# Local attention on one core: the product with V goes tile by tile, and the moves of each tile signal their own semaphore

### What is the reference?

```python
def local_attention(q, k, v):
    b, h, n, d = q.shape              # 8, 16, 256, 64
    w = WINDOW                        # 32
    ...
    bk2, bv2 = (look(bk), look(bv))   # each window sees itself and the one before
    sim = jnp.einsum('bhwie,bhwje->bhwij', bq, bk2) * QK_SCALE
    sim = jnp.where(mask, -jnp.finfo(sim.dtype).max, sim)
    attn = jax.nn.softmax(sim, -1)
    out = jnp.einsum('bhwij,bhwje->bhwie', attn, bv2)
```

### Which lines change?

The nine moves are issued tile by tile, five of the first tile and then four of the second, and each tile has its own pair of semaphores. `weigh` runs all matmuls of the first tile and then all of the second, with a wait ahead of each tile; before, each pair of heads went through both tiles in turn. The flag that starts the accumulation is set for the first pair of heads alone. The copy into `pc` waits for both semaphores in place of one. The order of the steps in TensorE's body is as before.

```diff
--- before.py
+++ after.py
@@ -38,7 +38,7 @@
 TABLE_G = -0.5 * NORM_G ** 3
 NVEC = 9
 SLABS = 2 * NW + 1
-LANDED = 16 * SLABS
+LANDED = (16 * (NW + 1), 16 * NW)
 START = 32
 VLAG = 3
 AHEAD = 1
@@ -191,7 +191,7 @@
         g_k_mm g_k g_kz g_q_mm g_q g_x g_v_mm g_v g_s g_mx g_sub g_exp g_void g_pt g_pT g_o g_oT g_tok g_tokev g_num g_acc
         g_den g_att g_attT_mm g_attT g_y g_res
         split_hi split_lo xh_set xl_set s_qk s_v sq_set v_set ss_set over_set ssm_set ssl_set guess_set nw1_set nw2_set nw3_set rn_set t1_set t2_set add_set qn_set
-        tq_mm tk_mm qT_set kz_set s_mm mx_set sub_set exp_set sum_set inv_set pn_set pt_mm pc_set moved0 moved1 o_mm o_set
+        tq_mm tk_mm qT_set kz_set s_mm mx_set sub_set exp_set sum_set inv_set pn_set pt_mm pc_set moved0 moved1 moved2 moved3 o_mm o_set
         f_y f_x1 f_cen f_sq f_var f_ln f_rs f_rq f_xa f_u f_xm f_xn f_gm f_gev f_gelu f_am f_h f_y2 f_new
         o_t o_add""".split()
         S = {n: ctx.enter_context(nc.semaphore(n)) for n in names}
@@ -231,9 +231,9 @@
                 body(i, i % 2)
 
 
-        def moves_done(i, g, back):
-
-            return LANDED * (2 * i + (g - back) // 2 + 1)
+        def moves_done(i, g, back, t):
+
+            return LANDED[t] * (2 * i + (g - back) // 2 + 1)
 
         def gunit(b, c, back=0):
             return b + (c - back) // GU, (c - back) % GU
@@ -332,10 +332,11 @@
                 k = g % 2
                 sp.wait_ge(S["pc_set"], done(i, g))
                 wait(sp, "o_mm", done(i, g, 2))
-                moves = [(WIN, WIN, 0, 0, 0), (2 * WIN, WIN, 0, NW, P - WIN), (3 * WIN, WIN, 0, NW + 1, 0)]
-                moves += [(t * 2 * WIN, 2 * WIN, w, t * (NW + 1) + w, (w - 1) * WIN) for t in range(TT) for w in range(1, NW)]
-                for r, n, w, slab, d0 in moves:
-                    sp.dma_start(pT[d0:d0 + n, k, slab, :], pc[r:r + n, k, w, :]).then_inc(S[f"moved{k}"], 16)
+                firsts = [(WIN, WIN, 0, 0, 0), (2 * WIN, WIN, 0, NW, P - WIN)], [(3 * WIN, WIN, 0, NW + 1, 0)]
+                for t in range(TT):
+                    moves = firsts[t] + [(t * 2 * WIN, 2 * WIN, w, t * (NW + 1) + w, (w - 1) * WIN) for w in range(1, NW)]
+                    for r, n, w, slab, d0 in moves:
+                        sp.dma_start(pT[d0:d0 + n, k, slab, :], pc[r:r + n, k, w, :]).then_inc(S[f"moved{2 * t + k}"], 16)
 
             for i in range(ITERS):
                 l, b = i // B, i % B
@@ -669,7 +670,8 @@
                     return
                 k = g % 2
                 act.wait_ge(S["pt_mm"], done(i, g))
-                wait(act, f"moved{k}", moves_done(i, g, 2))
+                for t in range(TT):
+                    wait(act, f"moved{2 * t + k}", moves_done(i, g, 2, t))
                 act.activation(pc[:, k].rearrange("p w (h n) -> p h w n", h=HG),
                                PS[:, 6, :].rearrange("p (h w n) -> p h w n", h=HG, w=NW), ACT.Copy).then_inc(S["pc_set"], 1)
 
@@ -1214,18 +1216,18 @@
                 if not live(i):
                     return
                 k = g % 2
-                pe.wait_ge(S[f"moved{k}"], moves_done(i, g, 0))
                 later = done(i, g) + VLAG
                 pe.wait_ge(S["v_set"], min(later, NG * ITERS) if isinstance(i, int) else later)
                 wait(pe, "o_set", done(i, g, 1))
-                for a in range(PR):
-                    for t, q0, slabs in ((0, 0, slice(0, NW + 1)), (1, P, slice(NW + 1, SLABS))):
+                for t, q0, slabs in ((0, 0, slice(0, NW + 1)), (1, P, slice(NW + 1, SLABS))):
+                    pe.wait_ge(S[f"moved{2 * t + k}"], moves_done(i, g, 0, t))
+                    for a in range(PR):
                         for e in range(2):
                             h = 2 * a + e
                             n = (slabs.stop - slabs.start) * WIN
                             last = pe.matmul(PS[e * DH:(e + 1) * DH, 2, a * N + q0:a * N + q0 + n],
                                              v[:, p, g, t, h * DH:(h + 1) * DH], pT[:, k, slabs, h * WIN:(h + 1) * WIN],
-                                             start=(t == 0), stop=(t == 1), skip_group_check=True)
+                                             start=(t == 0 and a == 0), stop=(t == 1), skip_group_check=True)
                 last.then_inc(S["o_mm"], 1)
 
             def project_out(f, p, half):
```

### What does the profiler show before the change?

The page is one execution under the profiler, slowest core; times in us unless marked ns, Lnnn a source line. Parts: engine busy times, 40 slices in busy tenths (PEclk is TensorE's granted clock), DMA queues, the critical chain, the costliest instruction groups (busy, mean ns, idle before and its releaser), DMA issues.

```text
span 2098.9 us, 55481 instructions
## 1 busy us (share of the span) xinstructions
PE 1912.1 (91%) x18114; PEld 1501.2 (72%) x18114; DVE 1575.7 (75%) x2298; ACT 1583.1 (75%) x3135; POOL 1460.0 (70%) x2210
## 2 busy tenths in 40 slices
PE   3999996899999999999999999999999999999985
PEld 2777774677777777777777777777777777777763
DVE  4777774677787878787878787878787878787773
ACT  2666664687888888888888888888888888888873
POOL 2323224877787878787878787878787878787770
PEclk9999998999999999999999999999999999999999
DMA  4000000111111111111111111111111111111111
GB/s 95 5 8 4 8 5 5 27 35 33 38 31 46 42 36 32 36 32 45 43 34 33 34 40 47 31 36 31 46 41 37 30 37 30 47 40 37 31 33 35
DMA packets 153863, 69.99 MB, mean 33 GB/s; under 512 B 39604, under 2 KB 152770, under 8 KB 153794
## 3 DMA queue, kind: packets, MB, share of 16 engines
q1 hardware_dynamic: 153794, 69.17, 13.3%
HBM read 19.77 MB, written 1.05 MB: 10 GB/s over the span
## 4 chain that ended last, share of the span: by engine, by line
PE 40%; SPq 24%; DMA 9%; issue 5%; ACT 3%; DVE 0%; ACTq 0%; POOL 0%; DVEq 0%; POOLq 0%
SPq L338 24%; PE PS L1226 10%; DMA pT<-pc 9%; PE PS L1156 6%; PE PS L1184 6%; PE PS L1241 5%; PE PS L1200 4%; PE PS L1296 3%; PE PS L1169 3%; ACT pc L673 3%; PE PS L1255 1%; PE PS L1193 1%; PE PS L1210 1%; PE PS L1261 0%; ACT arena L648 0%
## 5 line engine op out<-in xcount | busy, mean ns | idle before, releaser
L497 POOL TENSOR_TENSOR arena<-arena,rn 128x512 f32<-128x512 f32 x384 | 392.9, 1045 | 29.1 <-POOL rn L485 9.3
L468 POOL TENSOR_TENSOR arena<-arena 128x512 f32<-128x512 f32 x192 | 245.5, 1278 | 103.5 <-DVE arena L896 103.5
L1226 PE MATMUL PS<-pT,arena 128*64 128x160 f32 (+1 forms) x3072 | 232.7, 294 | 87.0 <-DMA pT<-pc 87.0
L889 DVE TENSOR_TENSOR arena<-PS,rot 128x1024 f32<-128x1024 f32 x192 | 234.0, 1219 | 71.5 <-ACT arena L622 60.6
L1226 PEld LDWEIGHTS PS<-pT,arena 128*64 128x64 f32 x3072 | 187.1, 137 | 136.3 <-issue 69.0
L458 POOL TENSOR_TENSOR arena<-arena,rinv 128x512 f32<-128x512 f32 x192 | 200.8, 1046 | 101.3 <-DVE rinv L924 101.2
L1184 PE MATMUL PS<-ident,arena 128*128 128x128 f32 x1536 | 238.1, 278 | 28.6 <-ACT arena L648 16.8
L469 POOL TENSOR_TENSOR arena<-arena 128x512 f32<-128x512 f32 x192 | 247.2, 1287 | 0.0
L896 DVE TENSOR_TENSOR arena<-PS,rot 128x1024 f32<-128x1024 f32 x192 | 233.4, 1216 | 1.4
L1184 PEld LDWEIGHTS PS<-ident,arena 128*128 128x128 f32 x1536 | 175.4, 141 | 80.5 <-issue 45.5
L903 DVE TENSOR_REDUCE ss<-arena 128x16 f32<-128x1024 f32 x192 | 231.9, 1208 | 0.0
(11 more groups left out here) (147 smaller groups left out, 4719.2 us busy)
## 6 DMA issues: line engine op xcount, KB each, us to landing
pT<-pc SPq DMA_DIRECT2D x1152, 32.0 KB, 1.9
w_raw<-in_L_ffn_Wqkv SPq DMA_DIRECT2D x56, 192.0 KB, 2.6
pT<-pc SPq DMA_DIRECT2D x576, 16.0 KB, 1.8
wo<-in_L_ffn_Wo SPq DMA_DIRECT2D x6, 512.0 KB, 4.1
w<-in_L_ffn_W SPq DMA_DIRECT2D x6, 341.0 KB, 3.3
sk<-xT SPq DMA_DIRECT2D x2, 512.0 KB, 6.3
result<-x_tok SPq DMA_DIRECT2D x4, 256.0 KB, 2.8
x_tok<-in_L_attn_x SPq DMA_DIRECT2D x1, 896.0 KB, 5.5
```

The costliest lines, as they stand in the source:

```text
L468: pool.tensor_tensor(s4[:, :, 0:hd], s4[:, :, 0:hd], r4[:, :, hd:DH], ALU.add)
L497: pool.tensor_tensor(dst, src, norm.to_broadcast([P, TT, HG, DH]), ALU.mult).then_inc(S["qn_set"], 1)
L889: dve.tensor_tensor(t1[:, g % 2].rearrange("p (u h d) -> p u h d", u=4, h=HG), qk4, cos, ALU.mult).then_inc(S["t1_set"], 1)
L1226: last = pe.matmul(PS[e * DH:(e + 1) * DH, 2, a * N + q0:a * N + q0 + n], v[:, p, g, t, h * DH:(h + 1) * DH], pT[:, k, slabs, h * WIN:(h + ...
```

### What were the times without the change?

| | |
|---|---|
| time, median of 3 runs | 2102.27 us (2099.93 to 2104.52) |
| profiled execution: its time, its span | 2100.67 us, 2098.9 us |
| TensorE matmul busy | 1912.1 us (91%) |
| VectorE, ScalarE, GpSimd busy | 75%, 75%, 70% |
| chain that ended last | TensorE 40%, SyncE's issues at L338 24%, DMA from pc to pT 9% |
| mean granted TensorE clock | 0.991 |

### Faster or slower?

The kernel now needs 2.8% less time.

The median is 2044.78 us (2044.11 to 2045.15) against 2103.39 us before in the same comparison: a ratio of 0.9718, 95% interval 0.9694 to 0.9742. That is 2.8% or 58.6 us faster. The profiled execution took 2044.11 us with a span of 2042.3 us, 56.6 us less than the span before, at a mean granted clock of 0.987.

The account below looks back on a forecast made before the run. The prediction took TensorE to bound the kernel, with a cyclic detour over the copy, nine moves and product. Saving 0.5 us in each of 105 waits, 52 us, gave 2102 - 52 = 2050 us, range 2032 to 2088.

Parts of the forecast that it names:

- A cyclic detour over copy, nine moves and product: On TensorE's path: probabilities copied, nine moves issued in turn, then the product with V; TensorE waits 87.0 us in all.
- The first tile's matmuls, estimated at 0.67 us of 1.20, slide into the wait: In the product with V: 160 of 288 columns run before the last landing, leaving 0.53 us behind it; ceiling 70 us.
- 0.5 us in each of 105 waits, 52 us: TensorE's waits for the moves, in 105 of 192 products: each shortened by 0.5 us, 52 us in all.
- The five moves of the first tile land 2.6 us sooner: In the nine moves: the first tile needs only the first five, landing about 2.6 us sooner, before TensorE is free.
- ScalarE has only 0.90 us to give before it limits: ScalarE idled 0.90 us for the product's end; beyond that gain it would limit instead of TensorE's wait.
- The strongest way to the other side: In every product: the second wait drains TensorE's queue, 0.23 us each, 44 us, giving about 2146 us; slower had chance 0.11.

### Why was the prediction right?

The main cause of the 2.8% is that the first tile's matmuls of the product with V now run while the last of the nine moves are still under way. Before, where the product waited, all of it came behind the last landing and ended 1.24 us after it in one group of heads and 1.43 us in another; now it ends 0.70 us after it. TensorE's waits for these moves and the step's busy time together fell from 319.7 to 262.0 us, 57.7 us for 56.6 us of span. With the whole change but both waits put ahead of the product, the kernel took 2100.71 us, as before (ratio 0.9997, 0.9983 to 1.0011). So it is the place of the second wait alone that gains.

The Trainium skill, "DMA: Bandwidth & Descriptors", section "Rules for kernel authors", says to issue a DMA early, compute, and wait on its semaphore late. The runs agree: moving only the wait is worth 2100.71 - 2044.78 = 55.9 us.

- *A cyclic detour over copy, nine moves and product bounds the kernel.* Right: shortening one step of it shortened the kernel, and the share of SyncE's issues in the chain that ended last fell from 24% to 6%, and TensorE's rose from 40% to 68%.
- *The first tile's matmuls, estimated at 0.67 us of 1.20, slide into the wait, and 0.53 us are left behind the last landing.* Right in kind: with only half of them ahead of the second wait, the gain was 28.7 us, 49% of the change's 58.6, and the product ended 0.97 us after the last landing. The size was too large: in a product that pauses nowhere the second tile's matmuls begin 0.59 us after the first tile's (1007.75 against 1007.16 us in one product), and 0.70 us are left behind the landing.
- *0.5 us in each of 105 waits, 52 us, because some waits are shorter than 0.67 us and ScalarE limits.* The number is near, and partly by luck, since its reasons are not what set it. Measured to the end of the last product, 61.3 us were gained, 0.58 us a wait. Short waits hardly held it down: the waits were 0.24 to 3.60 us, 80 of the 105 between 0.55 and 0.80, and after the change TensorE's weight loads still stop for the second tile in 105 products, 37.7 us in all. The limit was the work: it took 0.54 us off the time behind the landing (1.24 to 0.70 us). In about 48 steps another 0.19 us came from a start 0.04 us after the landing in place of 0.23 us, which the prediction did not count; why it came late is not shown. Together these make some 66 us; where the 5 us above the 61.3 went was not followed. Some 4.7 us were lost again behind the last product, where the mean granted clock was 0.61 in place of 0.89; that was not foreseen either.
- *The five moves of the first tile land 2.6 us sooner, before TensorE is free.* Right, with room: the first tile usually landed 2.58 us ahead of the second, and with the old order of issue, in which the first tile's last move is sixth and not fifth, the kernel took 2045.08 us, no different.
- *ScalarE has only 0.90 us to give before it limits.* No sign that it limited: its waits for this product fell from 107.5 us to 44.5 us and did not vanish, and it has 2% of the chain that ended last.
- *The strongest way to the other side, a second wait that drains TensorE's queue in each product, 2146 us.* It did not happen. A product that waited for nothing takes 1.20 us with one wait and with two, where TensorE stops for the second tile its matmuls begin 0.04 us after the landing, and the kernel with both waits ahead of the product, which also has the second wait ahead of each copy, is not slower than before.

The start flag is set for the first pair alone because both pairs' sums are now open at once in one PSUM bank. The Trainium skill, "PSUM — Partial Sum Buffer", section "PSUM: the matmul accumulator", says that of two sums open at once in the same bank and the same quadrant of 32 partitions only one may begin with this flag: a second flagged matmul clears the state of the first sum, whose next matmul without the flag then overwrites it. No run here shows that.

### What carries over to other kernels?

Where an engine waits for a row of transfers that are issued one after another, look whether part of its work needs only the first of them: a semaphore for each part, and the work ordered so that all that needs the early part comes first, hides that work in the wait. The gain for each wait is at most the work that can go ahead, here 0.54 us a step, and cannot exceed the wait. It added up here, 61.3 us over 105 waits, because the end of the step lies on the chain that releases the next round; a kernel in which it does not was not run. To see what is left, look at the time from the last landing to the end of the step, and at the waits of the weight loads beside those of the matmuls. The order of the loops counts as much as the semaphores: with the same semaphores and half the work ahead of the wait, half the gain was there, and with both waits at the front none.

### What did the runs show of the hardware that was not expected?

A wait that is already satisfied in the middle of TensorE's stream of matmuls had no price in the trace: 1.20 us for the sixteen records with one wait and with two.

A pause inside a group of matmuls can hide in its busy time: the change's busy time of the product rose from 232.7 to 246.7 us with the same 3072 records, and its list of waits has 18 entries where the weight loads have 105, so the fall of the waits alone, 71.7 us, overstates the 56.6 us of span.

The clock at the end of the program differs between the kernels. Behind the last product the mean granted clock was 0.61 in the change and with the old order of issue, and the work there took 30.8 us in both; in the kernel before, with both waits ahead of the product and with half the work ahead it was 0.89 to 0.90, and the work took 25.6 to 26.1 us. Each was profiled once, and what lowers the clock there is not shown.
